# The low bf16 part of queries and keys: subtracted on GpSimd in place of VectorE

### What does this kernel compute?

```python
h = edges(x)                                        # 8 x 256 x 256
qkv = layernorm(h) @ w_qkv + b_qkv
q, k, v = split(qkv)                                # per head
attn = softmax(0.25 * q @ k.T); h = h + (attn @ v) @ w_proj + b_proj
h = h + layernorm(h) @ ternary(weight).T
qkv = layernorm(h) @ W_qkv.T + b_qkv
q1, k1, v1 = split(qkv)
# second layer: features of queries and keys
qf = exp(proj(q1) - rowmax(proj(q1)) + 1e-4)        # proj: pm @ q, 64 features
kf = exp(proj(k1) - rowmax(proj(k1)) + 1e-4)
out = (qf @ (kf.T @ v1)) / (qf @ kf.sum() + 1e-6)
h = h + out @ W_proj.T + b_proj
h = h + gated_ffn(layernorm(h))                     # 8-bit fake quantisation
```

### Which lines change?

Part `[:, 2]` of the split, the low part of both layers, is written by GpSimd. On VectorE it stood directly behind the middle part; on GpSimd it stands behind the bias addition of the second layer (L = 1) or at the end of the step (L = 0).

```diff
@@ gpsimd @@
+            def split_low(b, L):
+
+                pool.wait_ge(rest[L], b * 3 + 2)
+                g.tensor_tensor(parts[L][:, 2], qkf[L][:], parts[L][:, 1], ALU.subtract).then_inc(rest[L], 1)
+
@@ gpsimd, step @@
                     rstd_of(i + 1, 0)
                 if here[-1]:
                     add_bias(i - 1, 1, h2_done)
+                    split_low(i - 1, 1)
                 if here[-2]:
                     rstd_of(i - 2, 3)
                 if here[1]:
+                    split_low(i + 1, 0)
                     if first(i + 1):
                         ternary_mean()
@@ vector @@
-            def split_low(b, L):
-                dve.wait_ge(rest[L], b * 3 + 2)
-                v.tensor_tensor(parts[L][:, 2], qkf[L][:], parts[L][:, 1], ALU.subtract).then_inc(rest[L], 1)
@@ vector, step @@
                 if here[-1]:
                     split_middle(i - 1, 1)
-                    split_low(i - 1, 1)
                 if here[-2]:
                     residual(i - 2, 1)
...
                     split_high(i + 1, 0)
                     split_middle(i + 1, 0)
-                    split_low(i + 1, 0)
```

### Where does the old version spend its time?

One profiled execution on the slowest core, in us unless ns is written; L12 is line 12 of the kernel. 1 busy time (PEld: TensorE's weight loads), 2 busy tenths in 40 slices (PEclk: granted clock), 3 DMA queues, 4 the chain that ended last, 5 costly groups with the idle time before them and its releaser, 6 DMA issues. The chain is left out here.

```text
span 545.4 us, 9650 instructions
## 1 busy us (share of the span) xinstructions
PE 438.4 (80%) x3640; PEld 294.7 (54%) x3644; DVE 398.4 (73%) x738; ACT 243.0 (45%) x326; POOL 79.2 (15%) x124
## 2 busy tenths in 40 slices
PE   0768499789999999999999999996995855559654
PEld 0244255557577567757757765774754643324243
DVE  5855815857996998799699789868776265279995
ACT  1033062174457338445733743662473313139562
POOL 6001001010111102020110211101010010003326
PEclk9978679899999999999999999997998885859869
DMA  7705006034215404412440430223040040000004
GB/s 244 244 12 165 2 4 171 1 106 123 68 29 148 118 1 119 136 40 54 122 117 0 117 100 17 77 55 106 1 119 3 1 115 3 1 0 1 0 19 136
DMA packets 42453, 39.48 MB, mean 72 GB/s; under 512 B 5384, under 2 KB 41656, under 8 KB 42424
## 3 DMA queue, kind: packets, MB, share of 16 engines
q1 hardware_dynamic: 42424, 39.09, 25.6%
HBM read 11.36 MB, written 2.10 MB: 25 GB/s over the span
## 5 line engine op out<-in xcount | busy, mean ns | idle before, releaser
L641 DVE TENSOR_REDUCE negm<-score 128x4 f32<-128x1024 f32 x64 | 75.7, 1219 | 18.7 <-PE score L1032 18.1
L853 ACT ACTIVATE pt<-score 128x1024 f32<-128x1024 f32 x64 | 62.0, 1026 | 13.8 <-PE score L1062 13.2
L971 PE MATMUL heads_out<-gpad,band 128*128 128x512 f32 x96 | 52.0, 661 | 18.3 <-DMA halo<-gpad 16.8
L997 PE MATMUL bank<-xt,wqkv 128*128 128x256 f32 x256 | 63.0, 396 | 1.6 <-ACT xt L824 1.6
L997 PEld LDWEIGHTS bank<-xt,wqkv 128*128 128x128 f32 x256 | 48.3, 196 | 14.9 <-issue 7.7
L1032 PE MATMUL score<-ks,qs 96*128 96x256 bf16 x256 | 40.5, 297 | 10.0 <-ACT qp L862 4.1
L468 POOL TENSOR_TENSOR hb<-h,bproj 128x512 f32<-128x512 f32 x16 | 20.3, 1272 | 191.2 <-DVE h L685 132.2
L858 ACT ACTIVATE kp<-kp,small 128x1024 f32<-128x1024 f32 x16 | 18.4, 1149 | 53.3 <-DVE kp L656 53.3
L1062 PE MATMUL score<-qs,ks 99*128 99x256 bf16 x256 | 36.7, 282 | 6.7 <-DMA qs<-mt 5.4
L836 ACT ACTIVATE qkf<-bank,bqk 128x256 f32<-128x256 f32 x64 | 26.7, 468 | 30.6 <-PE bank L997 30.6
L1032 PEld LDWEIGHTS score<-ks,qs 96*128 96x128 bf16 x256 | 24.0, 104 | 26.0 <-DVE negm L641 7.4
(11 more groups left out here) (167 smaller groups left out, 805.3 us busy)
## 6 DMA issues: line engine op xcount, KB each, us to landing
qs<-parts SPq DMA_DIRECT2D x96, 128.0 KB, 2.4
ks<-parts SPq DMA_DIRECT2D x96, 128.0 KB, 2.4
xin<-in_x SPq DMA_DIRECT2D x8, 768.0 KB, 4.9
out_h<-hall SPq DMA_DIRECT2D x8, 256.0 KB, 2.1
wqkv<-in_L_attn_w_qkv SPq DMA_DIRECT2D x1, 768.0 KB, 5.3
wqkv<-in_L_attn_W_qkv SPq DMA_DIRECT2D x1, 768.0 KB, 6.3
kp<-in_L_ffn_w_down SPq DMA_DIRECT2D x1, 704.0 KB, 8.1
pt<-in_L_ffn_w_gate SPq DMA_DIRECT2D x1, 640.0 KB, 6.9
```

The lines of the kernel that those rows point to most:

```text
L641: v.tensor_reduce(negm[0][:, t, n:n + 4], score[g % 2][:, :, :].rearrange("p a (b s) -> p (a b) s", b=2), AX.X, ALU.max, negate=True).then ...
L853: a.activation(pt[:, g % 4].rearrange("p h t s -> p h (t s)"), score[g % 2][:, :, :], ACT.Exp).then_inc(exp_done, 1)
L971: last = mm(edges[:, o, :], band[:, o, dx, :], gpad[:, :, dx:dx + D], start=(dx == 0), stop=(dx == 2))
L997: last = mm(dst[:, c * S:(c + 1) * S], wqkv[L][:, kc, col:col + P], xt[:, kc, :], start=(kc == 0), stop=(kc == KC - 1))
```

### How fast was the old version?

| | before |
|---|---|
| median of 3 runs | 544.56 us (544.5 to 551.36) |
| profiled execution, time | 547.22 us |
| profiled execution, span | 545.4 us |
| PE busy | 438.4 us, 80% |
| DVE busy | 398.4 us, 73% |
| ACT busy | 243.0 us, 45% |
| POOL busy | 79.2 us, 15% |
| L614 DVE first subtraction, x16 | median 1.226 us |
| L618 DVE middle copy, x16 | median 0.693 us |
| L622 DVE low subtraction, x16 | median 1.226 us |
| L343 stack transfers, x192, issue on SyncE's queue | median 0.599 us (qs), 0.606 us (ks) |
| L343 stack transfers, issue to landing | 2.4 us |

### What was predicted before the run?

The prediction took TensorE to set the pace in the steady steps and summed 544.6 + 2 (steady steps) + 2 (last step) - 2 (earlier key maxima, lighter start) to about 546.5 us, range 541 to 553.

### Faster or slower?

New time over old: 1.0093, so slower.

| | before | after |
|---|---|---|
| median, first comparison (20 runs each) | 549.95 us (544.50 to 553.32) | 553.85 us (549.59 to 558.47) |
| ratio | | 1.0093, 95% interval 1.0068 to 1.0118 |
| span of the profiled execution | 545.4 us | 547.8 us |
| PE busy | 438.4 us | 438.7 us |
| DVE busy | 398.4 us | 380.6 us |

The kernel became slower, by 0.9% in this comparison. The ratio is worked out from the single executions, without those more than 1.5% above their kernel's fastest (their means are 554.1 and 549.1 us), and is not the quotient of the two medians, which would be 1.0071. The three runs that stood ahead of the change (median 544.56 us) lay low: with 20 runs the kernel before has a median of 549.95 us. Two later comparisons of the same change gave 1.0014 (0.9978 to 1.0051) and 1.0053 (1.0013 to 1.0093); what moves it is part of what follows.

The account below looks back on a forecast made before the run.

Parts of the forecast that it names:

- TensorE sets the steady steps: Steady steps: TensorE's matmuls follow without a gap around the feature products and set the pace, about 47 us a step.
- the low part would come late behind the bias addition: Second layer's subtraction on GpSimd: starts at about 260.5 us instead of 256.77, ends at about 263.05 instead of 258.0.
- The term of 0 to 0.5 us for each steady step: Feature products want the last part at 266.20 us, it lands at 266.1 to 266.7: some 2 us over seven steps.
- The term of 2 us for the end: Last step, where transfers wait behind one another: 2 us added.
- the rstd: Behind GpSimd's subtraction: 2.55 us late; the wait before the maxima leaves 0.9 us, which the next wait absorbs.
- The 2 us given back for earlier key maxima and a lighter start: Key maxima and start of the kernel: earlier maxima and less work at the start give back about 2 us.
- the start of the sum at 544.56 us: Whole kernel: the time before the change, put in the sum as 544.6 us, to which the terms were added.
- The rival (VectorE sets the early steps, 539 us): Early steps: VectorE, 9 tenths busy, sets them; 1.2 to 2.45 us in three of them and shorter waits give 539 us.

### Why the prediction missed

The prediction was 546.5 us with a range of 541 to 553, 1.9 us more than the 544.56 us of the kernel before. In the first comparison the change took 553.85 us (median of 20 executions) against 549.95, which is outside the range; by the means it was 554.1 against 549.1 us, a ratio of 1.0093. Of the 7.4 us between forecast and median, 5.4 us are the level at which the sum began, and 2 us are a difference larger than forecast.

Of the 5.0 us between the means, the waits that the change adds make 1.2 to 2.6 us, and the rest goes with TensorE's clock.

**The main cause of the loss** that the change itself makes is the place of the second layer's low part. On GpSimd it stands behind a bias addition that waits for VectorE's residual. So its two transfers are late, and TensorE waits for them in the last two steps, ahead of the seventh and the eighth image's feature products (the first products of the second layer that need all parts of the queries). With the change TensorE waited 1.3 and 7.3 us there in three traces, before it waited 0 and 5.8 us, and the stretch from the sixth image's feature products to the eighth's grew from 88.1 to 90.4 us, by 2.3 us. With both subtractions still on GpSimd but this one ahead of the bias addition, the stretch was 88.3 and 88.1 us. With the subtraction on VectorE but late there, it was 96.2 us, and the ratio 1.0194. So it is the place, and not the engine or the length of the instruction.

Not all of the 2.3 us stays. Behind the eighth image's feature products, where TensorE's clock rose early, the executions with the longer waits were 0.9 us faster up to the feed-forward (30.7 us against 31.6, three traces each), which leaves about 1.2 us, 0.2% of the time. In traces where the clock stayed low there, about 2.6 us are left.

**The rest of the 0.9%** goes with TensorE's granted clock, and differed from one comparison to the next. Of the change's executions, 19 of 20 had a mean clock of 0.906 or less where the ratio was 1.0093, 9 of 12 where it was 1.0053, and 2 of 12 where it was 1.0014. Between an execution at 0.906 and two at 0.915 the trace differs behind the eighth image's feature products: 34.2 us to the feed-forward's first maximum against 30.7, with equal waits. Over 85 executions of the kernel before and 43 of the change whose clock was recorded, the spans were:

| | mean span at 0.914 to 0.919 | below that |
|---|---|---|
| before, 85 executions | 544.8 us (39 of 85) | 549.2 at 0.911 to 0.912 (34), 549.7 at 0.903 to 0.907 (12) |
| change, 43 executions | 547.6 us (13 of 43) | 551.5 at 0.903 to 0.909 (27), 554.9 at 0.897 to 0.900 (3) |

Class against class the change is 2.8 us slower in the upper and 2.3 us in the next one (551.5 - 549.2), but the classes are coarse: an unchanged copy of the kernel before had 545.7 us in the upper class where the kernel before had 544.3 in the same comparison. In the comparison that ran the change beside the kernel with its subtraction ahead of the bias addition, the change took 547.8 us against 546.4 in the upper class and 550.4 (two executions) against 549.2 below it. That is 1.2 to 1.4 us more, as in the traces. The medians of the two were alike all the same, 550.10 and 549.97 us, since 10 of 12 executions of the change were in the upper class and 4 of 12 of the other.

Why one program has so many executions in the lower classes in one comparison (19 of 20) and so few in another (2 of 12) stays open. That the longer waits push them there is not borne out: with only the second layer's part on GpSimd, behind the bias addition and with the same waits, 17 of 21 executions were in the upper class; with the subtraction ahead of the bias addition and no longer waits, 7 of 22.

Point by point:

- That TensorE sets the steady steps was right. TensorE was busy for 229.8 and 229.9 us of the same 236, and a step took 46.9 us before and after.
- That the low part would come late behind the bias addition was right. GpSimd took 2.13 us where 2.55 had been estimated; operands that were ready at 258.17 us were taken up at 261.76.
- The term of 0 to 0.5 us for each steady step, 2 us in all, failed: no steady step showed a wait of TensorE for these transfers. The subtraction ended at 263.90 us and the feature products began at 267.51, just after two issues (1.2 us) and a landing (2.4 us).
- The term of 2 us for the end was right in size, 2.3 us up to the eighth image's feature products, but it falls in two steps and not in the last alone. By the kernel's order the last step but one has no first-layer products of a new image for TensorE to work on, so the slack that hides the lateness in a steady step is not there. This reason is argued from the order; no run tested it alone.
- That the rstd (the factor of the last norm, which GpSimd computes behind the subtraction) would come late at no cost was right: VectorE waited 3.50 us for it instead of 1.40. The wait of 1.67 us for the feature products took up most of this; VectorE's maxima then began 0.85 us behind the start of the feature products instead of 0.67, and the step kept its length.
- The 2 us given back for earlier key maxima and a lighter start failed as well. The key maxima did come 1.3 us earlier against the feature products (7.89 us behind their start instead of 9.15), but TensorE showed no wait there that this could shorten. From the first score products to the first feature products it took 71.6 us instead of 71.4, and TensorE's waits for VectorE there kept their lengths (3.1 us instead of 2.8 for the maxima, 2.3 and 2.9 us for the others, before and after). Of VectorE's 17.8 us none came back: its waits for the rstd alone rose from 10.5 to 25.2 us. One wait of TensorE did shrink, the one for the residual in front of the last image's first-layer scores, from 1.97 to 0.85 us, but there the wait for the stack rose from 2.88 to 4.36 us.
- So a cost of 2 us that did not come and a gain of 2 us that did not come cancelled. That the sum's 1.9 us lie between the 1.2 and 2.6 us that the traces show for the change itself is luck, except for the term for the end.
- **The step that failed** is the start of the sum at 544.56 us with no term for TensorE's granted clock. This was a median of three runs of which two lay at the lowest of the kernel's values; twenty runs gave 549.95, 5.4 us more. A spread of 544.5 to 551.36 us was in view. The recorded executions of the kernel before show spans of 542.5 to 550.5 us at mean clocks of 0.919 to 0.903, a wider spread than the change's own cost, and in the first comparison all but one of the change's executions had 0.906 or less.
- The rival (VectorE sets the early steps, 539 us) fell: the time from the first score products to the first feature products was 71.4 us before and 71.6 after.

### What carries over to other kernels?

When work moves to an idle engine, look at what stands in front of it in that engine's order: an instruction that waits for something late hands its wait to everything behind it. The same 2.13 us of work behind such a wait made TensorE's last feature products 2.3 us late, and ahead of it 0 to 0.3 us. Look at the drain as well as the steady step: here lateness that cost nothing in the steady steps cost 2.3 us in the last two. Take the level of a kernel from many runs and the effect from traces stretch by stretch: here a change of 1.2 to 2.6 us stood beside differences of 2 to 4 us that one program showed by its granted clock.

### What did the runs show of the hardware?

TensorE's clock has two levels in these traces, 1.00 (2.4 GHz) and 0.50 (1.2 GHz), and fell where TensorE had long waits. In the steady steps, with TensorE busy for 97% of the time, it was 1.00; behind the eighth image's wait of 5.8 us the kernel before shows 0.50 from 448 to 458 us:

```profile
448.00:458.00 10.00, 4.26 (x66) 3.62 (x66) 7.82 (x10) 2.24 (x3) 0.00 (x0) 0.50 0.01 2
```

The Trainium skill ("TensorE: Matmul & The Clock Gate", section "What's actually happening") puts it so: "the default state is throttled, and activity releases the throttle". The traces agree, with those numbers. What was not expected is that one program with the same waits comes out at 30.7 or 34.2 us for the same stretch.

At the start VectorE was held up by GpSimd: a small product that took 0.16 us before took 2.05 us after, while GpSimd's first subtraction ran from 44.09 to 46.21 us. The timeline of DVE after:

```profile
43.93 0.16 DVE L703 TENSOR_SCALAR ffn_clip<-ffn_clip 128x2 f32<-128x2 f32 x1
44.13 0.17 DVE L705 RECIPROCAL ffn_sig<-ffn_clip 128x2 f32<-128x2 f32 x1
44.21 2.05 DVE L708 TENSOR_SCALAR pmf<-pmf 16x64 f32<-16x64 f32 x1
46.30 0.18 DVE L710 CAST pmp<-pmf 16x64 bf16<-16x64 f32 x1
```

In the kernel before:

```profile
44.36 0.16 DVE L705 TENSOR_SCALAR pmf<-pmf 16x64 f32<-16x64 f32 x1
```

After the change it ends within 0.05 us of GpSimd's instruction. By the Trainium skill ("SBUF — State Buffer", section "Who interferes with whom") the two engines share a pair of ports, and the second of two instructions that want it stands still until the first ends; this row agrees. It cost nothing here: TensorE was 1.1 us later than before both ahead of it and behind it. In the steady step at 228.71 us the two VectorE instructions beside the first layer's subtraction (L657 and L659, which read the products in PSUM) kept their lengths, 1.21 and 1.22 us against 1.22 and 1.23.

GpSimd's reduction over partitions (L479) started 5.83 us after the subtraction in front of it with no wait shown but "issue", 4.3 us after its operand was ready (VectorE's sum ended at 47.79 us, the reduction began at 52.05), where it had started 0.14 us after its operand before. VectorE waited 4.7 us for it, off the path. The reason wasn't sought.
